# Attention probabilities from 128-column instead of 32-column matmul tiles, with a new instruction order

## The chip, the cores and the metric

The kernel runs on all eight cores of one Trainium2 chip. Each core computes a share of the output rows and nothing is exchanged. The metric is the device time of the slowest core in microseconds (us). Engines are named as in the profile: PE is TensorE (PEld its weight loads), DVE VectorE, ACT ScalarE, POOL GpSimd and SP SyncE, whose queue issues most transfers.

## The reference

One transformer block in float32, on x of 2048 positions by 128 features, with 16 heads of 8 features:

```python
x = x + attention(layernorm(x), Wq, Wkv, Wo)        # causal, max-subtracted softmax
x = x + ffn(layernorm(x), w_gate, w_up, w_down)     # inner width 352
# attention, per head:
sim = where(causal_mask, -max, (q * dh**-0.5) @ k.T)
e   = exp(sim - max(sim, axis=-1))
out = (e @ v) / (sum(e) + 1e-8)
# fp4_linear: x and w are both quantised in blocks of 16 along the last axis
scale = maximum(max(abs(xb)) / 6, 1e-12)
xq = GRID[searchsorted(MID, abs(xb / scale))] * sign(xb) * scale     # eight magnitudes
h  = silu(fp4_linear(x, w_gate)) * fp4_linear(x, w_up);  out = fp4_linear(h, w_down)
```

## The kernel before, in words

Core c owns rows c, c+8, c+16 and so on: 256 rows, in two segments of 128. All cores see the same 2048 keys, padded by the host so that the causal boundary falls alike on each.

**Setup.** The keys come in four chunks of 512. Each chunk, and the core's own rows (block "q"), are normalised, transposed and projected. The projections are split into three bfloat16 parts, so that one bfloat16 matmul over six products of parts gives nearly float32 accuracy. The parts are spread by DMA over the partitions of `QP` (queries) and `KP` (keys): six transfers of 128 KB for each of the five blocks, 30 in all. `POOL_SPREADS` says which are issued from POOL's queue; the others are on SP's.

**Scores.** Rows are handled in groups of 32, four groups a segment, and heads in quads (sets of four). A unit is the four groups of one segment with one quad: eight units. PE computes scores only to get each row's maximum: per bank four matmuls, one for each head, each with 32 stationary columns (the queries) and up to 512 moving ones (the keys), into the four quarters of the partitions; on the diagonal four mask products follow. DVE reduces each bank to a column of `part_max`, and at the unit's end to `neg_max`; POOL splits that in three bfloat16 parts, PE transposes them (`max_T`) and ACT copies them into three spare rows of `QP`. From then on the product of keys and queries is already lower by the maximum.

**Probabilities and PV.** A run is one quad over one segment or both: six runs. For each tile of 128 keys PE computes key by query products (step "prob"), ACT takes the exponential of the bank into one of twelve `probs` tiles, POOL zeroes the masked corner on the diagonal, and PE multiplies by V (step "pv"), again into four quarters of the partitions, 9 stationary columns each (8 features and the sum). When a run's last key tile is in, ACT copies the accumulator (`acc_sb`), PE transposes it (`out_T`), DVE divides.

**The rest.** For each segment: transpose (`attn_T`), output projection, residual, layernorm, quantisation in nine steps (0 to 5 on DVE, 6 to 8 on POOL but for the last segment), gate/up, SiLU, quantisation, down projection, output. The weights are quantised by the same nine steps: four jobs "w", two jobs "wd".

**The order.** `make_orders` plays the whole kernel once at build time with rough costs (`stages`, `STAGES`), ranks (`RANK`) and a patience per engine, and writes a fixed order for each engine. Nothing is decided on the chip: an instruction late on one engine holds all behind it there. `BANK_SHARE` is how many of the seven shared PSUM banks scores and probabilities may hold. Where PE has nothing to do it is given products of the identity (`idle`, the step "warm").

Two tiles need different array shapes. A matmul into 32 partitions uses a quarter of the array's columns, and the rows call it `128*32` (`128*9`, `128*3`); one into all 128 partitions is `128*128`.

Of the kernel before, what the change touches and what calls it, by code (L numbers as in the profile page):

```python
# [94 lines left out]
def quant_engine(job, i):  # L95

    return "pool" if i in POOL_STEPS and not (job[0] in "xh" and job[1] == SEGS - 1) else "vec"
# [7 lines left out]
def score_banks(s):  # L105

    banks = []
    for r in range(GROUPS):
        keys = STRIP * (GROUPS * s + r + 1)
        for n in range(keys // CHUNK):  # L110
            banks.append([(r, n * CHUNK, CHUNK, (n + 1) * CHUNK == keys, n)])
    banks.append([(r, STRIP * (GROUPS * s + r), STRIP, True, PARTS_MAX - 1) for r in range(0, GROUPS, 2)])
    return sorted(banks, key=bank_chunk)
# [6 lines left out]
def prob_subs(run, kt):  # L120

    segs = RUNS[run][0]
    return range(max(segs[0] * SUBS // SEGS, kt), (segs[-1] + 1) * SUBS // SEGS)
# [7 lines left out]
def key_tiles(run):  # L131
    return (RUNS[run][0][-1] + 1) * KEY_TILES // SEGS


def on_diagonal(run, kt):
    return kt >= RUNS[run][0][0] * KEY_TILES // SEGS
# [6 lines left out]

def run_of(s, g):
    return next(i for i, (segs, quad) in enumerate(RUNS) if quad == g and s in segs)

# [5 lines left out]
ISSUE_EACH = 0.016  # L152
LATENCY = 0.2
SAME_ENGINE = 0.1
LOAD_LATENCY = 2.2
DMA_LATENCY = 1.3
# [6 lines left out]
QUANT_US = (0.33, 0.08, 0.12, 0.25, 0.16, 0.16, 0.25, 0.25, 0.25)  # L163
# [1113 lines left out]
```

## Time and profile before

| | us |
|---|---|
| median of 3 runs (lowest, highest) | 117.03 (115.49, 118.12) |
| the profiled execution | 115.82 |
| its span, first to last instruction, slowest core | 114.0 |
| spans of the eight cores | 111.7 to 114.0 |
| PE, DVE, ACT, POOL busy | 100.4, 91.4, 67.3, 60.5 |
| granted TensorE clock, every core | 1.00 |

The span is the time between a core's first and last instruction; the execution is 1.8 us longer. "Busy" for PE is the union of matmuls whose ends are modelled and overlap, so it is nearly full whenever PE has work in a row. What a group of matmuls costs is read from the distance between its start and the next group's. "Idle before" is time in which an engine had no instruction running, and the arrow names what released it. The profile is of core 4.

### The profile page before, as it was taken

Reading aid. Unit: us, or ns where it says so; the run is one execution under the profiler, and the core shown is the slowest. Engines: PE = TensorE matmul, PEld = TensorE weight load, DVE = VectorE, ACT = ScalarE, POOL = GpSimd, SP = SyncE. Lnnn points to the kernel's source line nnn. Section 1 sums busy time; section 2 is a strip of 40 time slices with the busy share of each in tenths; the row PEclk is TensorE's granted clock in tenths of the full one; section 3 lists DMA queues with packets and bytes.
Section 4 is the critical chain, followed back from the end, with each engine's and each line's share of the span. In section 5 each row is a group of like instructions: output and inputs, shape, how many; then the busy total and the mean of one; then the engine's idle time right before and its main releaser. Section 6 shows DMA issues by size and latency. Waiting matters only on the chain.

```text
span 114.0 us, 5370 instructions; the slowest of 8 cores (111.7 to 114.0 us)
## 1 busy us (share of the span) xinstructions
PE 100.4 (88%) x2258; PEld 80.1 (70%) x2258; DVE 91.4 (80%) x283; ACT 67.3 (59%) x149; POOL 60.5 (53%) x182
## 2 busy tenths in 40 slices
PE   2999999919999799799999999977797989969794
PEld 2999879705668677344779558966685778959683
DVE  4849999948889999999999999999826203997940
ACT  3971559525327484389766978679979847002220
POOL 7467459192466892453544354379968860208200
DMA  3895377983740000000000000000000000000001
GB/s 78 213 276 134 97 216 218 225 217 94 189 115 26 6 6 6 3 0 6 0 6 6 0 6 0 9 0 6 9 6 0 9 6 0 6 0 0 0 23 29
DMA packets 5163, 6.39 MB, mean 56 GB/s; under 512 B 635, under 2 KB 4219, under 8 KB 5139
## 3 DMA queue, kind: packets, MB, share of 16 engines
q1 hardware_dynamic: 4563, 4.74, 16.7%
q0 software_dynamic: 288, 0.79, 2.6%
q10 hardware_dynamic: 288, 0.52, 1.5%
q8 instruction: 18, 0.29, 1.1%
q14 instruction: 6, 0.05, 0.1%
HBM read 1.98 MB, written 0.13 MB: 19 GB/s over the span
## 4 chain that ended last, share of the span: by engine, by line
DVE 59%; PE 18%; DMA 10%; POOL 5%; ACT 3%; issue 2%; SPq 2%
DVE part_max L971 27%; DMA x_sb<-x_keys 6%; DMA KP<-parts 4%; PE ps L1107 4%; PE ps L1076 4%; DVE part_max L973 3%; DVE q_a L728 3%; DVE stats L989 3%; DVE q_scale L721 3%; DVE q_m L731 2%; DVE xn L999 2%; POOL probs L800 2%; DVE q_m L733 2%; PE ps L1208 1%; DVE q_scale L723 1%
## 5 line engine op out<-in xcount | busy, mean ns | idle before, releaser
L879 ACT ACTIVATE probs<-ps 128x512 f32<-128x512 f32 (+9 forms) x96 | 39.5, 490 | 7.4 <-PE ps L1128 6.3
L971 DVE TENSOR_REDUCE part_max<-ps 128x1 f32<-128x512 f32 x64 | 39.4, 680 | 2.6 <-PE ps L1112 2.2
L1107 PE MATMUL ps<-KP,QP 128*32 128x512 bf16 (+1 forms) x320 | 31.2, 360 | 2.6 <-DMA KP<-parts 2.4
L1128 PE MATMUL ps<-QP,KP 128*32 128x256 bf16 (+15 forms) x640 | 31.1, 257 | 0.8 <-DVE attn L1024 0.8
L1155 PE MATMUL ps<-probs,V 128*9 128x128 f32 (+15 forms) x640 | 30.2, 257 | 0.4 <-POOL probs L800 0.3
L1076 PE MATMUL ps<-ident_b 128*128 128x128 bf16 x370 | 26.1, 231 | 2.0 <-POOL ident_b L787 2.0
L1076 PEld LDWEIGHTS ps<-ident_b 128*128 128x128 bf16 x370 | 24.2, 105 | 3.7 <-POOL ident_b L787 2.0
L800 POOL TENSOR_SCALAR_AFFINE_SELECT probs<-probs 128x64 f32<-128x64 f32 (+1 forms) x80 | 18.8, 247 | 15.0 <-ACT probs L879 13.6
L1128 PEld LDWEIGHTS ps<-QP,KP 128*32 128x32 bf16 x640 | 18.5, 96 | 4.9 <-DVE attn L1024 1.4
L1155 PEld LDWEIGHTS ps<-probs,V 128*9 128x9 f32 x640 | 17.3, 90 | 3.3 <-POOL probs L800 0.6
L1107 PEld LDWEIGHTS ps<-KP,QP 128*32 128x32 bf16 x320 | 11.5, 95 | 7.0 <-issue 3.3
L931 ACT CAST QP<-ps 3x512 bf16<-3x512 f32 x8 | 4.6, 578 | 8.8 <-PE ps L1183 8.8
L1112 PE MATMUL ps<-strip_mask,ident_b 128*32 128x256 bf16 x128 | 9.7, 273 | 0.0
L735 POOL TENSOR_TENSOR q_a<-q_a,q_m 88x256 f32<-88x256 f32 (+2 forms) x10 | 5.8, 589 | 4.9 <-DVE q_m L733 4.9
L737 POOL TENSOR_TENSOR q_a<-q_a,q_m 88x256 f32<-88x256 f32 (+2 forms) x10 | 5.8, 586 | 0.2
L973 DVE TENSOR_REDUCE part_max<-ps 128x2 f32<-128x512 f32 x8 | 5.5, 682 | 0.4 <-PE ps L1112 0.3
L809 POOL TENSOR_TENSOR rstd<-var_eps,minus_half 128x4 f32<-128x4 f32 (+1 forms) x5 | 5.0, 1001 | 0.4
L895 ACT CAST parts<-qk_rest 128x512 bf16<-128x512 f32 x5 | 3.1, 618 | 3.6 <-POOL qk_rest L673 1.8
L1183 PE MATMUL ps<-ident_b,neg_parts 128*3 128x128 bf16 x32 | 3.1, 218 | 2.3 <-POOL neg_parts L848 1.5
L1018 DVE TENSOR_SCALAR den<-ps 128x4 f32<-128x4 f32 (+1 forms) x6 | 0.9, 154 | 5.1 <-PE ps L1188 5.1
L901 ACT CAST parts<-ps 128x512 bf16<-128x512 f32 x4 | 2.3, 586 | 4.4 <-PE ps L1174 4.4
L673 POOL TENSOR_TENSOR qk_rest<-qk_rest,parts 128x512 f32<-128x512 f32 x2 | 2.5, 1232 | 4.5 <-ACT qk_rest L903 4.5
(106 smaller groups left out, 144.3 us busy)
## 6 DMA issues: line engine op xcount, KB each, us to landing
KP<-parts SPq DMA_DIRECT2D x19, 128.0 KB, 3.3
x_sb<-x_keys SPq DMA_DIRECT2D x3, 256.0 KB, 6.9
QP<-parts SPq DMA_DIRECT2D x5, 128.0 KB, 3.0
KP<-parts POOLq DMA_DIRECT2D x5, 128.0 KB, 3.2
wgu_in<-w_gate_up SPq DMA_DIRECT2D x1, 352.0 KB
wa<-w_attn ACTq DMA_DIRECT2D x1, 256.5 KB, 3.5
x_sb<-x_keys ACTq DMA_DIRECT2D x1, 256.0 KB, 6.8
wd_in<-w_down SPq DMA_DIRECT2D x1, 176.0 KB
```

Source lines behind the costliest of these rows:

```text
L735: ins = unit.tensor_tensor(a, a, m, ALU.add)
L737: ins = unit.tensor_tensor(a, a, m, ALU.subtract)
L800: nc.gpsimd.affine_select(out=newest, in_=newest, compare_op=ALU.is_ge, fill=0.0, base=CORES - 1, pattern=[[0, heads], [CORES, SUB]], chan ...
L809: nc.gpsimd.tensor_tensor(rstd[:, k, 0:t], var_eps[:, k, 0:t], minus_half[:, 0:t], ALU.pow).then_inc(rstd_done, 1)
L879: nc.scalar.activation(probs[:, i % P_RING, 0:n], ps[:, bank_of[step], 0:n], ACT.Exp).then_inc(prob_done, 1)
L971: ins = nc.vector.tensor_reduce(part_max[:, u, r, slot:slot + 1], filled_bank, AX_X, ALU.max)
L973: ins = nc.vector.tensor_reduce(part_max[:, u, 0:GROUPS:2, slot], filled_bank.rearrange("p (a w) -> p a w", w=w), AX_X, ALU.max)
L1076: pe.matmul(ps[:, ACC_BANK, OWN:OWN + P], ident_b[:], ident_b[:], start=True, stop=True, skip_group_check=True)
L1107: mm = pe.matmul(ps[GROUP * h:GROUP * (h + 1), slot, col:col + w], QP[:, 2 * g + k, head, sub * SUB:(sub + 2) * SUB], KP[:, 2 * g + k, k0: ...
L1112: mm = pe.matmul(ps[GROUP * h:GROUP * (h + 1), slot, col - STRIP:col], ident_b[:, 0:GROUP], strip_mask[:], start=False, stop=True, skip_gr ...
L1128: mm = pe.matmul(tile[c:c + GROUP, k * w:(k + 1) * w], KP[:, pair, kt * P + c:kt * P + c + GROUP], QP[:, pair, :, subs.start * SUB:subs.st ...
L1155: mm = pe.matmul(ps[rows:rows + DH + 1, ACC_BANK, end - n:end], V1[:, kt, g * QUAD + h, :], probs[:, i % P_RING, h % heads * n:(h % heads ...
```

## The change

The product of keys and queries for a probability tile used four matmuls of 32 stationary columns for each pair of heads; it now uses one of 128 (L1128 before, L1177 after). Output, moving operand and arithmetic are the same.

The tables behind the order are new. Runs are written as (first group, end group, quad); they cover the same work, with the last two in swapped order, and the eight units with them. The first two quads' accumulators go to their own places in `acc_sb`, so that the transposition of their outputs need not come before the next run's drain. The planner's costs are changed, it charges 0.11 us on PE between steps of a list it calls narrow (scores, PV, the maxima and the probabilities) and others and stays on one side while it can, it counts instruction fetches, score banks may be three instead of two, and the quantisation of weights waits until unit 5 has its maximum. Chunk 2's split moves from POOL to DVE, step 6 of the "w" jobs and steps 6 to 8 of "wd" too. Ten transfers are on POOL's queue instead of six.

```diff
-RUNS = [((0,), 0), ((0,), 1), ((0, 1), 2), ((0, 1), 3), ((1,), 0), ((1,), 1)]
-UNITS = [(s, g) for segs, g in RUNS for s in segs]
+RUNS = [(0, 4, 0), (0, 4, 1), (0, 8, 2), (0, 8, 3), (4, 8, 1), (4, 8, 0)]
+UNITS = [(max(lo, s * GROUPS), min(hi, (s + 1) * GROUPS), g) for lo, hi, g in RUNS for s in range(SEGS)
+         if lo < (s + 1) * GROUPS and hi > s * GROUPS]
 SETUPS = ("q", *range(CHUNKS))
-SPLIT_ON_VEC = ("q", 0, 1)
-POOL_STEPS = (6, 7, 8)
+SPLIT_ON_VEC = ("q", 0, 1, 2)
+WEIGHTS_BEHIND = len(UNITS) - 3
+POOL_JOBS = {"w": (7, 8), "wd": (), "x": (6, 7, 8), "h": (6, 7, 8)}
 
 ACT_LOADS = (1,)
-POOL_SPREADS = (("q", 1), (0, 2), (0, 5), (1, 1), (2, 1), (2, 2))
+POOL_SPREADS = (("q", 1), (0, 2), (1, 0), (1, 1), (2, 0), (2, 1), (2, 2), (2, 5), (3, 2), (3, 3))
...
-BANK_SHARE = {"score": 2, "prob": 5}
+BANK_SHARE = {"score": 3, "prob": 5}
...
-        return after("load_wf", extra=LOAD_LATENCY)
+        return after("load_wf", extra=LOAD_LATENCY) + after("max", WEIGHTS_BEHIND, by="vec")
...
-PATIENCE = {"pe": 0.13, "act": 0.58, "vec": 0.03, "pool": 0.19, "sp": 0.07, "dma": 0.0}
-
-RANK = {"score": -5.81, "max": -20.66, "ffn": 6.82, "weights": 41.99, "setup": (-15.0, -14.0, -13.0, -12.0, -11.0), "proj_v": 5.9,
-        "pv_lag": -0.43}
+PATIENCE = {"pe": 0.21, "act": 1.02, "vec": 0, "pool": 0.51, "sp": 0.25, "dma": 0}
+
+RANK = {"score": -8.55, "max": -16.57, "ffn": -0.84, "weights": 41.19, "setup": (-14.78, -14.64, -19.55, -13.56, -5.82),
+        "proj_v": 6.38, "pv_lag": -21.45}
...
+def narrow(step):
+
+    return step[0] in ("score", "pv", "max_T", "prob")
...
-                choices.append((max(ready, clock[eng]), rank(step), ready, step))
+                other = SWITCH_US if eng == "pe" and narrow(step) != in_narrow else 0.0
+                choices.append((max(ready, clock[eng]) + other, rank(step), ready, step))
             if choices:
+
+                if eng == "pe":
+                    urgent = [c for c in choices if c[1] < URGENT]
+                    same = [c for c in choices if narrow(c[3]) == in_narrow and c[3][0] != "warm" and c[0] <= clock[eng] + STAY_US]
+                    choices = urgent or same or choices
...
-                        for c in range(0, P, GROUP):
-                            mm = pe.matmul(tile[c:c + GROUP, k * w:(k + 1) * w], KP[:, pair, kt * P + c:kt * P + c + GROUP],
-                                           QP[:, pair, :, subs.start * SUB:subs.stop * SUB],
-                                           start=(k == 0), stop=True, skip_group_check=True)
+                        mm = pe.matmul(tile[:, k * w:(k + 1) * w], KP[:, pair, kt * P:(kt + 1) * P],
+                                       QP[:, pair, :, subs.start * SUB:subs.stop * SUB],
+                                       start=(k == 0), stop=True, skip_group_check=True)
```

PE in the middle of the scores (the last two-segment run). Before, L1107 is scores, L1128 probabilities, L1155 PV:

```order
L1107 MATMUL ps<-KP,QP 32x512 x4
L1128 MATMUL ps<-QP,KP 32x384 x4
L1155 MATMUL ps<-probs,V 9x240 x4
L1107 MATMUL ps<-KP,QP 32x512 x4
L1128 MATMUL ps<-QP,KP 32x352 x8
L1107 MATMUL ps<-KP,QP 32x512 x4
L1155 MATMUL ps<-probs,V 9x224 x4
```

The same place after; L1157 is scores, L1177 probabilities, L1204 PV:

```order
L1157 MATMUL ps<-KP,QP 32x512 x4
L1177 MATMUL ps<-QP,KP 128x320
L1157 MATMUL ps<-KP,QP 32x512 x4
L1177 MATMUL ps<-QP,KP 128x288
L1204 MATMUL ps<-probs,V 9x224 x4
L1204 MATMUL ps<-probs,V 9x208 x4
L1157 MATMUL ps<-KP,QP 32x512 x4
```

The first number of a shape is the stationary columns. Before, all shapes here are narrow; after, each probability step stands 128 wide between narrow ones. In PE's whole order the shape changes between narrow and 128 wide 20 times from the first to the last score before and 94 times after, and 10 and 42 times from the last score to the last PV.

PE at the first scores, with the semaphores each waits for. Before:

```order
L1107 MATMUL ps<-KP,QP 32x512 [waits ones_copied,ones_set,qk_spread_0,consts_ready,qk_spread_2_0,qp_cleared,shared_drained_vec,qk_spread_2_q,qk_spread_q]
L1107 MATMUL ps<-KP,QP 32x512 x3
L1112 MATMUL ps<-strip_mask,ident_b 32x256 x4
L1174 MATMUL ps<-xn_T,wa 128x512 [waits shared_drained_act]
L1107 MATMUL ps<-KP,QP 32x512 [waits shared_drained_act]
```

After:

```order
L1157 MATMUL ps<-KP,QP 32x512 [waits qk_spread_0,ones_copied,qk_spread_2_0,ones_set,qk_spread_1,consts_ready,qk_spread_2_1,qp_cleared,shared_drained_vec,qk_spread_2_q,qk_spread_q]
L1157 MATMUL ps<-KP,QP 32x512 x3
L1162 MATMUL ps<-strip_mask,ident_b 32x256 x4
L1157 MATMUL ps<-KP,QP 32x256 [waits shared_drained_act]
L1157 MATMUL ps<-KP,QP 32x256 x3
```

`qk_spread_1` and `qk_spread_2_1` are chunk 1's spreads: the first score now waits for them too.

PE behind the last PV. Before (L1229 and L1235 transpose weights, L1188 is `out_T`, L1192 `attn_T`, L1195 the output projection, L1208 gate/up):

```order
L1155 MATMUL ps<-probs,V 9x16 x4
L1229 MATMUL ps<-ident,wgu_in 128x88 x8
L1188 MATMUL ps<-ident,acc_sb 128x128
L1235 MATMUL ps<-ident,wd_in 88x128 x4
L1208 MATMUL ps<-wgu_T,fxq_T 128x176 x2
L1192 MATMUL ps<-ident,attn 128x128
L1208 MATMUL ps<-wgu_T,fxq_T 128x176 x2
L1195 MATMUL ps<-wa,attn_T 128x128
```

After (L1237 `out_T`, L1241 `attn_T`, L1248 the transposition of the quantised x, L1244 the output projection, L1257 gate/up):

```order
L1204 MATMUL ps<-probs,V 9x16 x4
L1237 MATMUL ps<-ident,acc_sb 128x128
L1241 MATMUL ps<-ident,attn 128x128
L1248 MATMUL ps<-ident,fx 128x128
L1244 MATMUL ps<-wa,attn_T 128x128
L1257 MATMUL ps<-wgu_T,fxq_T 128x176 x4
```

The weights' transposes now stand earlier, among the last PV products, and segment 0's gate/up behind segment 1's output projection.

## Rows read from the trace of the kernel before

**Rows 1.** The page: busy us (share of the span) and instructions.

```profile
PE 100.4 (88%) x2258; PEld 80.1 (70%) x2258; DVE 91.4 (80%) x283; ACT 67.3 (59%) x149; POOL 60.5 (53%) x182
```

**Rows 2.** Busy time by stage; columns in the first row.

```profile
core 4: us, PE busy (x) PEld busy (x) DVE busy (x) ACT busy (x) POOL busy (x), PEclk, DMA share, GB/s
36.80:74.30 37.50, 35.64 (x1004) 25.87 (x1000) 37.09 (x73) 26.77 (x65) 18.69 (x81) 1.00 0.02 4
74.30:93.20 18.90, 15.48 (x608) 12.73 (x596) 11.20 (x48) 15.88 (x42) 16.19 (x46) 1.00 0.02 5
```

**Rows 3.** The chain of waits: start, length (us), engine and line.

```profile
19.95 4.88 DMA KP<-parts
...
25.27 0.40 PE ps L1107 x4
...
37.70 7.17 DVE part_max L971 x12
...
74.30 0.17 DVE neg_max L979
...
75.61 0.76 DVE q_a L728 x2
...
93.14 0.23 PE ps L1155 x8
...
94.86 0.84 PE ps L1208 x4
...
97.07 0.21 DVE x L1032
...
98.90 0.29 DVE fx L1042
```

**Rows 4.** PE's timeline at the early scores: start, length, instruction.

```profile
29.38 0.28 PE L1112 MATMUL ps<-strip_mask,ident_b 128*32 128x256 bf16 x4
29.60 0.34 PE L1076 MATMUL ps<-ident_b 128*128 128x128 bf16 x3
29.87 0.40 PE L1107 MATMUL ps<-KP,QP 128*32 128x512 bf16 x4
30.20 0.68 PE L1076 MATMUL ps<-ident_b 128*128 128x128 bf16 x9
30.81 0.40 PE L1107 MATMUL ps<-KP,QP 128*32 128x512 bf16 x4
```

**Rows 5.** PE's timeline, later.

```profile
46.88 0.33 PE L1183 MATMUL ps<-ident_b,neg_parts 128*3 128x128 bf16 x3 [0.85 <-POOL neg_parts L848]
...
67.19 0.22 PE L1183 MATMUL ps<-ident_b,neg_parts 128*3 128x128 bf16 x1
...
71.31 0.48 PE L1107 MATMUL ps<-KP,QP 128*32 128x512 bf16 x4
71.53 0.48 PE L1128 MATMUL ps<-QP,KP 128*32 128x256 bf16 x8
71.75 0.56 PE L1155 MATMUL ps<-probs,V 128*9 128x176 f32 x8
72.04 0.48 PE L1107 MATMUL ps<-KP,QP 128*32 128x512 bf16 x4
...
72.78 0.37 PE L1107 MATMUL ps<-KP,QP 128*32 128x256 bf16 x4
...
83.69 0.22 PE L1128 MATMUL ps<-QP,KP 128*32 128x32 bf16 x8
83.75 0.37 PE L1155 MATMUL ps<-probs,V 128*9 128x112 f32 x8
```

**Rows 6.** ACT's timeline after the scores.

```profile
78.52 4.90 ACT L879 ACTIVATE probs<-ps 128x512 f32<-128x512 f32 x11
```

**Rows 7.** The issues on SP's queue: ns min/median/max, first and last start.

```profile
L763 SPq DMA_DIRECT2D KP<-parts x19: 546/598/1251, 15.4 to 32.7; - x19
```

More of the change, by code:

```diff
@@ L120, in prob_subs @@
 def prob_subs(run, kt):
-    segs = RUNS[run][0]
-    return range(max(segs[0] * SUBS // SEGS, kt), (segs[-1] + 1) * SUBS // SEGS)
+    lo, hi, _ = RUNS[run]
+    return range(max(2 * lo, kt), 2 * hi)
 def prob_width(run, kt):
@@ L206, in stages @@
         u, j = a
[L207 to L208 removed]
+        bank = score_banks(u)[j]
+        return ("pe", 0.215 + 0.107 * sum(diag for *_, diag, _ in bank)), ("vec", 0.62)
     if kind == "pv":
[L210 removed]
+        return ("pe", QUAD * max(prob_width(*a) / 2400, 4 * ISSUE_EACH)),
     if kind == "prob":
@@ L393, in rank, with instructions @@
     return RANK["setup"][block_no(a[0])]
+def instructions(step):
+    kind, *a = step
+    if kind == "score":
+        pieces = score_banks(a[0])[a[1]]
+        return 2 * QUAD * (len(pieces) + sum(diag for *_, diag, _ in pieces))
+    if kind == "prob":
+        return 4*heads_at_once(a[0], a[1])
+    if kind == "max_T":
+        return 2 * (UNITS[a[0]][1] - UNITS[a[0]][0])
+    return {"pv": 4 * QUAD, "warm": 2 * WARM_STEP}.get(kind, 12)
+def narrow(step):
+    return step[0] in ("score", "pv", "max_T", "prob")
 def make_orders():
@@ L457, in make_orders @@
         start, eng, step = best
+        if eng == "pe":
+            in_narrow = narrow(step)
         open_tasks[eng] = [o for o in open_tasks[eng] if o[1] != step]
         task = step, eng
+        if eng == "pe":
+            executed += instructions(step)
+            start = max(start, asked.get(executed // FETCHED, 0.0) + FETCH_US)
+            asked.setdefault((executed + ASKED_AT) // FETCHED, start)
         orders[eng].append(step)
@@ L963, in _ @@
                     i = score_no[step]
-                    bank = score_banks(UNITS[u][0])[j]
-                    r, _, w, _, slot = bank[0]
+                    bank = score_banks(u)[j]
+                    w, count = bank[0][2], len(bank)
+                    maxima = part_max[:, u].rearrange("p r n -> p (r n)")
+                    slots = [(r - UNITS[u][0]) * PARTS_MAX + n for r, _, _, _, n in bank]
                     vec.wait_ge(score_filled, i + 1)
@@ L1186, in _ @@
                         pe.wait_ge(acc_drained, a[0] + 1)
-                        for i in range(len(RUNS[a[0]][0])):
-                            mm = pe.transpose(bank[:, i * P:(i + 1) * P], acc_sb[:, i], ident[:])
+                        for i, s in enumerate(segs_done(a[0])):
+                            mm = pe.transpose(bank[:, i * P:(i + 1) * P], acc_sb[:, RUNS[a[0]][2], s * P:(s + 1) * P], ident[:])
                     elif kind == "attn_T":
```

153 lines of the change are left out of this document (79 added, 74 removed), and 3 rows, old and new, of the table QUANT_US.

## The prediction

> **What bounds the kernel now.** I read the page's shares, then busy time by stage, then the chain of waits, then PE's timeline, because only the last shows what a matmul costs beside its neighbours. The shares [rows 1], PE 88% and DVE 80%, are too even to decide. By stage they do [rows 2]. From 36.8 to 74.3 us DVE is busy 37.1 of 37.5 us, and the chain [rows 3] runs through its score reductions: twelve take 7.17 us, 0.598 each. The program has 72 banks of scores, 43.1 us; with 8 final maxima of 0.17 (1.4) and the outputs drained in that stretch (four, about 1.6 in all) 46.1 us. From 74.3 to 93.2 ACT is busiest, 15.9 of 18.9 us: its exponentials run without a gap, eleven in 4.90 us [rows 6]. From the end of the last PV at 93.36 everything is a serial tail. PE is "busy" 35.6 of 37.5 us in the DVE stage, but its matmuls overlap, so this is no price; I price PE by the distance between starts.
>
> **What PE's work costs.** In [rows 5] four score products of 32 stationary columns, 512 moving, start 0.22 us before the next group, and so do eight probability products of 256. Four column tiles run side by side: 512 columns at 2.4 GHz are 0.213 us (the granted clock is 1.00 throughout [rows 2]). The eight PV matmuls of 176 take 0.29. Even eight probability products of only 32 columns take 0.06 us (83.69 to 83.75), 7.5 ns each: issue doesn't bound the narrow form, columns do. A 128-wide product has the array to itself: nine of 128 columns take 0.50 us [rows 4]. Two of 256 columns are then 0.21 us, **the same as the eight narrow ones they replace**. For the narrowest tiles two wide products may cost up to 0.11 against 0.06, which I leave out. The reshaping removes three of four probability matmuls and, by itself, no time.
>
> The Trainium skill would make more of it ("TensorE: Matmul & The Clock Gate", Part 1): starts are never closer than about 25 ns, however few the columns. By that the eight products of a narrow tile would cost at least 0.20 us and the change would save some 0.09 us on each of 42 tiles, an estimated 3.9 us of PE. The row at 83.69 has 7.5 ns, so the trace disagrees.
>
> **What it adds: changes of shape.** [Rows 4] show three. Four masks of 256 columns (0.107 us) start at 29.38, the 128-wide product after them at 29.60: 0.11 too much. Three wide products (0.16) stand before the next narrow one, 0.27 later: 0.11. Nine (0.50) take 0.61: 0.11. Before, scores, probabilities and PV are all narrow and follow each other free. After, every visit to the probabilities is entered and left. Counting shapes in PE's order gives 20 changes between first and last score before and 94 after; between last score and last PV, 10 before and 42 after.
>
> That a change of tiling mode drains the array is what the Trainium skill states too ("TensorEngine Tiling (Array Packing)", Key Properties). By that rule the clusters decide the cost, not the instruction count; the trace agrees, with 0.11 us each.
>
> **First to last score.** PE before: scores 15.4, masks 3.3, probabilities 8.6, PV 7.7, transposes of the maxima 1.5, projections 1.7, keep-warm products 1.8, outputs 0.4: 40.4, and 20 x 0.11 = 2.2: 42.6 us. It took 47.5, 25.27 to 72.78 [rows 3, 5], at DVE's pace; PE had 4.9 to spare. A check where PE has no slack: from 67.19 to 72.04 the columns sum to 4.88, elapsed is 4.85 [rows 5]. After: 38.1 (1.0 fewer warm products, 1.1 of PV and probabilities pushed behind the last score, 0.2 of outputs) and 94 x 0.11 = 10.3: **48.4 us against DVE's 45.0** (three drains fewer). The two are not even in time: to the 35th bank PE needs 20.3 and DVE 21.4; from there on PE 28.1 and DVE 23.6. The first part goes at the old pace: 32 banks took 21.6 us (25.27 to the transposes at 46.88), so 35 take 21.4 (bare DVE) to 23.6, and I take 22.9. The second takes 28.1 and 0.9 for waits. The planner now allows three score banks in flight instead of two, which lets PE run ahead where it is fast and nothing where it is slow.
>
> **Setup.** The first bank of scores is now one that reads chunk 1, so 18 spreads must have landed instead of 12. Chunk 1's were issued right behind; SP takes 0.6 us for one [rows 7] and has nine of K before the first score instead of seven, the rest being on POOL's queue. Bounds: 0 (the transfers of both were under way together) and 1.2 us (two issues). I take 0.8, as the last needed one already took 4.88 us on full DMA engines [rows 3]. POOL's four added issues stand before the first maxima and the chunk 3 split, where it waited anyway. First score 26.1, last 26.1 + 22.9 + 28.1 + 0.9 = 78.0, **+5.2**.
>
> **Last score to last PV.** Before: PE 14.9 us of work in 20.4, at ACT's pace. After PE has what was pushed back (1.1), the weight transposes (1.0) that used to follow, and 3.5 us more of changes (42 for 10): 20.5 us. ACT by [rows 6] needs about 0.08 us a tile and 0.83 ns a column (eleven tiles, 4672 columns): 13.2 us for the last two runs, 2.9 for what is left of run 3, 1.5 of casts and copies, 1.4 for transposed weights: 19.0. PE is again the slower; with 0.5 of waits 21.0. Last PV ends at 99.0 instead of 93.36, **+5.6** in all. The weight quantisation on DVE all falls here: 12 instructions that used to fill its wait before the scores, and 10 taken from POOL. A wide one of 88x256 costs 0.38 [rows 3], so 22 cost at most 8.4; four are short and some narrower, I take 6.5. With two output drains (1.0) and the 11.2 busy of before [rows 2] DVE has 18.7 us in a stretch of 21. PE's length is the cover; without it segment 0's feed-forward slips and takes the tail's gain with it. POOL is rid of ten instructions and its masks queue behind fewer.
>
> **Tail.** Before, after the last PV, PE transposed the gate/up weights, ACT copied them, and the first gate/up of segment 0 (0.84) stood ahead of segment 1's attention transpose [rows 3]; x was added at 97.07 and normalised at 98.90, 5.5 us after 93.36. Now the weights are done; x follows after some 2.2 us, but two halves of segment 0's gate still stand on DVE before the norm, which comes 4.3 after. **-1.2**, bounds 0 and -1.5. The 15 us behind it are alike.
>
> **Sum:** +5.6 - 1.2 = +4.4 on the profiled execution's own 115.8: 120.2. That execution lies 1.2 below the median of the three runs (117.03); halfway between, **120.8 us**.
>
> **Rivals.** *The change of shape costs nothing here* (faster). If a wide product's weights come in while PE waits for a bank anyway, PE needs 38.1 to the last score and DVE's 45.0 bind, 1.1 sooner; setup +0.8; then ACT's 19.0 and 0.5 of waits against 20.4, -0.9; tail -1.2: -2.4, so 114.0 on the same footing. For it: PE had idle time. Against: nothing in [rows 4] is hidden. It decides when a change costs under 0.073 us, where PE's sum to the last score meets DVE's. 0.15.
> *Partly covered* (no change). At 0.08 us effective, PE needs 45.6 and 1.4 of waits to the last score (-0.5), the last stretch stays at 20.4 since ACT and PE meet there, setup +0.8, tail -1.2: -0.9, 115.5. For it: ACT and PE lie close in the last stretch. 0.20.
> *Ping-pong* (slower still). PE's order is fixed; each bank that waits for ACT or DVE now stops the slowest engine. Before, 4.9 us of waits were lost to the last score; the same again on PE's 48.4 adds some 4: 125. 0.12.
> My forecast has 0.53.
>
> **Numbers.** A measurement of this kernel can tell about 2% (2.3 us) from no change. The forecast's own range is 118 to 123.5 (0.02 us per change either way is 2.7). With the partly covered case, half of the fast one and most of ping-pong: 115 to 125. Faster 0.15, within 2% 0.20, slower 0.65.
>
> **What would show it.** In the changed kernel's profile: 0.11 us more than the columns at each change between L1177 and its neighbours; DVE's reductions with idle time before them that ends on PE, from about the 35th bank; the last final maximum near 79 us instead of 74.3; a chain of waits through PE rather than through the reductions; ACT waiting for probability products in the last stretch. Wrong would be: reductions still back to back and the last maximum at 74 or before; a first score after 27; the norm of segment 1 more than 5 us behind the last PV.

## The result and the profile after

The changed kernel took 122.33 us (median of 4 runs), the kernel before beside it 117.58 us (4 runs). The ratio is **1.048, 95% interval 1.032 to 1.064: slower**. In some executions of any of these kernels the cores of a die are some per cent slower (132.12 us once for the changed kernel, 121.36 once for the one before); every ratio here leaves those out, so it isn't the quotient of the two medians. The profiled execution took 122.15 us, its span on core 1 119.9 us.

The page of the changed kernel, shares, a group of DVE and one of ACT (last column: idle time before them, and what ended it), then the chain by line:

```profile
PE 108.5 (90%) x1733; PEld 70.8 (59%) x1733; DVE 97.2 (81%) x295; ACT 67.9 (57%) x148; POOL 56.0 (47%) x174
...
PE 63%; DVE 19%; DMA 8%; POOL 3%; ACT 2%; issue 2%; SPq 2%; POOLq 0%
PE ps L1177 17%; PE ps L1204 16%; PE ps L1157 13%; DVE part_max L1022 5%; DMA x_q<-x_own 4%; PE ps L1127 4%; DMA KP<-parts 3%; DVE xn L1050 3%; PE ps L1162 2%; DVE stats L1040 2%; SPq L813 2%; PE ps L1272 2%; PE ps L1223 2%; PE ps L1232 1%; PE ps L1237 1%
...
L1022 DVE TENSOR_REDUCE part_max<-ps 128x1 f32<-128x512 f32 (+1 forms) x72 | 45.4, 684 | 6.4 <-PE ps L1162 3.3
L931 ACT ACTIVATE probs<-ps 128x512 f32<-128x512 f32 (+9 forms) x96 | 40.1, 488 | 11.4 <-PE ps L1177 9.4
```

PE has 525 matmuls fewer than in [rows 1] and is busy 8 us longer. In the chain [rows 3] had the reductions; now it is PE that everything follows, with probabilities, PV and scores in turn, and the reductions and the exponentials both wait for it.

By stage, the changed kernel on core 1: first score to 35th reduction, to the last maximum, to the last PV, and behind it; columns in the first row. The last row is a stretch of the setup:

```profile
core 1: us, PE busy (x) PEld busy (x) DVE busy (x) ACT busy (x) POOL busy (x), PEclk, DMA share, GB/s
26.70:49.52 22.82, 22.65 (x455) 13.07 (x455) 21.50 (x40) 11.78 (x28) 10.69 (x38) 1.00 0.21 55
49.52:78.76 29.24, 28.80 (x429) 11.80 (x430) 25.15 (x46) 20.02 (x45) 10.40 (x51) 1.00 0.01 2
78.76:99.81 21.05, 20.61 (x444) 13.32 (x444) 18.12 (x76) 17.78 (x47) 14.40 (x41) 1.00 0.02 4
99.81:119.90 20.09, 16.13 (x203) 14.81 (x202) 13.35 (x65) 3.74 (x12) 4.72 (x12) 1.00 0.03 7
8.80:12.20 3.40, 3.40 (x29) 3.04 (x27) 3.20 (x18) 0.97 (x2) 2.38 (x4) 0.50 0.48 129
```

In the first stage DVE is full and PE too. From the 35th bank on DVE works 25.2 of 29.2 us and PE 28.8: against [rows 2] the two have changed places. The last PV ends at 99.81 instead of 93.36.

PE's timeline in the second stage (start, length, instruction; `128*128` is the wide form):

```profile
53.50 0.40 PE L1157 MATMUL ps<-KP,QP 128*32 128x512 bf16 x4
53.83 0.35 PE L1177 MATMUL ps<-QP,KP 128*128 128x416 bf16 x1
54.11 0.59 PE L1204 MATMUL ps<-probs,V 128*9 128x240 f32 x8
54.52 0.40 PE L1157 MATMUL ps<-KP,QP 128*32 128x512 bf16 x4
54.73 0.29 PE L1162 MATMUL ps<-strip_mask,ident_b 128*32 128x256 bf16 x4
54.96 0.34 PE L1177 MATMUL ps<-QP,KP 128*128 128x384 bf16 x1
```

A score bank followed by masks starts 0.21 us before them, but 0.33 before a wide product (53.50 to 53.83). The masks, 0.107 of columns, stand 0.23 before one (54.73 to 54.96). The wide product of 416 columns (0.173) stands 0.28 before PV. Each entry and each exit costs 0.11 to 0.12 us, and nothing covers it here.

### The profile page after: what moved, and what is told of

Same layout as the page of the kernel before. It is cut to its first block, busy times and chain, and to the rows that moved or that the text cites. A ratio compares the mean times of both kernels' runs of the same rounds, so it can differ in the third digit from the quotient of the medians.

```text
span 119.9 us, 4313 instructions; the slowest of 8 cores (117.7 to 119.9 us)
## 1 busy us (share of the span) xinstructions
PE 108.5 (90%) x1733; PEld 70.8 (59%) x1733; DVE 97.2 (81%) x295; ACT 67.9 (57%) x148; POOL 56.0 (47%) x174
## 4 chain that ended last, share of the span: by engine, by line
PE 63%; DVE 19%; DMA 8%; POOL 3%; ACT 2%; issue 2%; SPq 2%; POOLq 0%
PE ps L1177 17%; PE ps L1204 16%; PE ps L1157 13%; DVE part_max L1022 5%; DMA x_q<-x_own 4%; PE ps L1127 4%; DMA KP<-parts 3%; DVE xn L1050 3%; PE ps L1162 2%; DVE stats L1040 2%; SPq L813 2%; PE ps L1272 2%; PE ps L1223 2%; PE ps L1232 1%; PE ps L1237 1%
## 5 line engine op out<-in xcount | busy, mean ns | idle before, releaser
L1022 DVE TENSOR_REDUCE part_max<-ps 128x1 f32<-128x512 f32 (+1 forms) x72 | 45.4, 684 | 6.4 <-PE ps L1162 3.3
L1157 PE MATMUL ps<-KP,QP 128*32 128x512 bf16 (+1 forms) x320 | 28.4, 362 | 2.6 <-DMA KP<-parts 2.6
L1177 PE MATMUL ps<-QP,KP 128*128 128x256 bf16 (+15 forms) x160 | 25.8, 260 | 0.3 <-DVE part_max L1022 0.3
L1127 PE MATMUL ps<-ident_b 128*128 128x128 bf16 x325 | 23.9, 235 | 2.0 <-POOL ident_b L837 2.0
L1204 PE MATMUL ps<-probs,V 128*9 128x128 f32 (+15 forms) x640 | 24.0, 258 | 0.0
L1177 PEld LDWEIGHTS ps<-QP,KP 128*128 128x128 bf16 x160 | 10.5, 97 | 16.8 <-DVE part_max L1022 6.4
L1204 PEld LDWEIGHTS ps<-probs,V 128*9 128x9 f32 x640 | 11.7, 90 | 7.2 <-issue 3.9
L1157 PEld LDWEIGHTS ps<-KP,QP 128*32 128x32 bf16 x320 | 9.2, 95 | 8.7 <-issue 4.4
L881 POOL DMA_DIRECT2D KP<-parts x9 | 4.9, 549 | 1.5 <-ACT parts L951 1.4
L1223 PE MATMUL ps<-xn_T,wa 128*128 128x512 f32 (+1 forms) x10 | 5.3, 636 | 0.0
L1050 DVE TENSOR_SCALAR xn<-x_sb,mean_var,rstd 128x128 f32<-128x128 f32 x16 | 4.4, 342 | 0.9 <-POOL rstd L859 0.9
L787 POOL TENSOR_TENSOR q_a<-q_a,q_m 88x256 f32<-88x256 f32 (+2 forms) x8 | 4.8, 608 | 0.3 <-DVE q_a L785 0.3
L1227 PEld LDWEIGHTS ps<-wa,xn_T 128*128 128x128 f32 x32 | 4.0, 192 | 1.4 <-issue 1.2
```

Source lines behind the costliest of these rows:

```text
L881: pool.dma_start(dst[r:MAX_ROW:PRODUCTS], parts[:, block_no(b), which[r]]).then_inc(qk_spread_2[b], 16)
L1022: ins = nc.vector.tensor_reduce(maxima[:, slots[0]:slots[-1] + 1:slots[-1] - slots[0] or 1], pieces, AX_X, ALU.max)
L1050: nc.vector.tensor_scalar(xn[:, n, t], tokens[:, t], mean_var[:, n, t, 0:1], rstd[:, n, t:t + 1], ALU.subtract, ALU.mult).then_inc(xn_done, 1)
L1127: pe.matmul(ps[:, ACC_BANK, OWN:OWN + P], ident_b[:], ident_b[:], start=True, stop=True, skip_group_check=True)
L1157: mm = pe.matmul(ps[GROUP * h:GROUP * (h + 1), slot, col:col + w], QP[:, 2 * g + k, head, GROUP * r:GROUP * (r + 1)], KP[:, 2 * g + k, k0: ...
L1177: mm = pe.matmul(tile[:, k * w:(k + 1) * w], KP[:, pair, kt * P:(kt + 1) * P], QP[:, pair, :, subs.start * SUB:subs.stop * SUB], start=(k ...
```

## The experiments

To compare whole kernels I give medians over the eight cores of the profiled execution: of the first score and of the span, and between them the differences of the medians at which the last maximum was ready and the last PV ended. "Changes" are PE's changes between narrow and 128 wide: first score to 35th bank / to last score / to last PV. Steps of the planner that issue nothing are left out; the expectations count some of them in (96 and 12 for 94 and 10). Ratios are to the kernel before on the same chip.

| kernel | changes | first score | to last maximum | to last PV | behind it | span | ratio (95%) |
|---|---|---|---|---|---|---|---|
| before | 18/2/10 | 23.8 | 49.2 | 18.9 | 20.5 | 112.4 | 1 |
| the changed kernel | 32/62/42 | 24.8 | 52.2 | 21.1 | 20.4 | 118.5 | 1.048 (1.032-1.064) |
| 1 narrow products, changed order | 8/2/6 | 24.6 | 46.5 | 18.9 | 20.1 | 110.1 | 0.983 (0.972-0.993) |
| 2 wide products, order of before | 46/56/66 | 23.6 | 54.2 | 21.5 | 19.8 | 119.1 | 1.063 (1.052-1.073) |
| 3 wide, gathered order | 18/14/12 | 24.5 | 49.7 | 21.4 | 25.5 | 121.1 | 1.094 (1.086-1.102) |
| 4 narrow, gathered order | 12/4/12 | 24.5 | 49.6 | 20.3 | 26.1 | 120.5 | 1.063 (1.049-1.078) |
| 5 wide in the first two runs | 32/2/6 | 24.4 | 46.7 | 19.3 | 20.5 | 110.9 | 0.983 (0.975-0.991) |
| 6 wide in the last two runs | 8/2/38 | 24.4 | 46.4 | 20.4 | 20.2 | 111.3 | 0.995 (0.990-1.000) |
| 7 narrow, chunk 0 first | 12/0/8 | 22.5 | 47.3 | 30.8 | 21.0 | 121.6 | 1.070 (1.061-1.079) |
| 8 narrow, norm first | 8/2/6 | 24.5 | 46.4 | 18.9 | 22.9 | 112.7 | 1.009 (1.004-1.014) |
| 9 narrow, two score banks | 12/2/6 | 24.5 | 47.4 | 18.5 | 20.2 | 110.4 | 0.995 (0.990-0.999) |
| 10 narrow, new ranks | 12/0/6 | 22.1 | 47.1 | 18.4 | 20.3 | 107.9 | 0.968 (0.959-0.976) |

### What a change of shape costs by itself

A stretch on PE alone before the first transposes of the kernel before, groups of 128 moving columns in turn:

```diff
+            def group(width, cols):
+                for c in range(0, P, width):
+                    pe.matmul(ps[c:c + width, ACC_BANK, OWN:OWN + cols], ident_b[:, c:c + width], ident_b[:, 0:cols], ...)
+            for pattern in ([(32, 128)] * 12, [(128, 128)] * 12, [(32, 128), (128, 128)] * 8,
+                            [(32, 128), (128, 128), (128, 128), (128, 128)] * 6, [(64, 128)] * 12,
+                            [(64, 128), (128, 128)] * 8, [(64, 128), (32, 128)] * 8, ...
```

> The kernel before with a measuring stretch on PE ahead of its real work (about 15 us more in all, which delays the rest): products of the identity in groups of four 32-column, two 64-column or one 128-column matmul, first each form alone, then alternating. Theory (a change costs a fixed 0.11 us, as it drains the array): 128 moving columns cost 0.055 us a group alone in each form; alternating 32 and 128, 0.165 each; one narrow group and three wide 0.22 + 0.22; 64 against 128 and 64 against 32 cost the same 0.11, as those are modes too; with 32 moving columns the change costs 0.11 again. Rival (what costs is the exposed weight load, of 32 or 64 columns less than of 128): the change into a narrow form is cheaper than the one into a wide form, and 64 against 32 cheaper than 32 against 128.

PE by pattern on core 4, each row a pattern from its first start to the next one's: twelve wide; eight times four narrow and one wide; six times four narrow and three wide; eight times two of 64 and one wide; eight times two of 64 and four of 32. Then with 32 moving columns: three times four narrow and one wide; the same four times, at the lower clock; twelve groups of four narrow ones:

```profile
core 4: us, PE busy (x), PEclk, DMA share, GB/s
7.25:8.03 0.78, 0.78 (x21) 1.00 1.01 341
8.03:10.68 2.65, 2.65 (x42) 1.00 0.71 193
10.68:13.34 2.66, 2.66 (x43) 1.00 0.00 2
14.04:16.72 2.68, 2.68 (x30) 1.00 0.03 6
16.72:19.39 2.67, 2.67 (x49) 1.00 0.00 0
19.39:20.14 0.75, 0.75 (x22) 1.00 0.00 0
20.41:21.56 1.15, 1.15 (x22) 0.50 0.00 0
21.57:22.05 0.48, 0.48 (x49) 0.50 0.00 0
```

Read the lengths; the counts take in neighbours that overlap. A lone wide product takes 0.065. Eight pairs take 2.65, 0.332 each, where their columns are 2 x 0.053: 0.225 for two changes, **0.113 us each**. With three wide ones between, a round is 0.443, columns 0.213: 0.230 for two, so the size of the cluster is free. 64 against 128 costs the same (0.335), and 64 against 32 too (0.334): it is the change, not the width. Nor is it the columns: with 32 moving ones a pair takes 0.25 where the columns are 0.027, again 0.11 a change. At a granted clock of 0.50 a pair takes 0.287; with 0.053 for its columns at 1.2 GHz, 0.12 is left for a change, so the price hardly follows the clock. The rival in my expectation, an exposed weight load that grows with the columns loaded, falls with this: the change into a narrow form isn't much cheaper, and 64 against 32 costs what 32 against 128 does. On core 0 the pattern of 64 against 32 began later and met a granted clock of 0.63: 3.32 instead of 2.67 us.

### The wide product and the order, apart

Experiment 1 puts the four narrow matmuls back into the changed kernel and leaves its order:

```diff
-                        mm = pe.matmul(tile[:, k * w:(k + 1) * w], KP[:, pair, kt * P:(kt + 1) * P], ...)
+                        for c in range(0, P, GROUP):
+                            mm = pe.matmul(tile[c:c + GROUP, k * w:(k + 1) * w], KP[:, pair, kt * P + c:kt * P + c + GROUP], ...)
```

> The changed kernel with four 32-column matmuls per pair again, in the same order on every engine. Theory (changes of shape make PE the bound): PE's shape changes fall from about 94 to 12 up to the last score and from 42 to 6 behind it, 118 fewer or 13 us of PE. PE then needs some 39.5 us from first to last score, under DVE's 45, so DVE sets the pace again: last maximum near 73.5 us, last PV near 93, span about 113, a ratio to the kernel before of 0.98 to 1.00. Rival (the new order or the moved work is what costs, the shapes are hidden): the time stays where the changed kernel's is, ratio 1.04 to 1.05.

Experiment 2 makes the opposite edit in the kernel before, with its order.

> The kernel before with the 128-column matmul alone, order unchanged. Theory: 104 changes up to the last score and 66 behind it, against 24 and 10; PE needs 40.4 + 11.4 = 51.8 us to the last score and about 21 behind it: last score near 78, last PV near 99.5, tail as before, ratio 1.05 to 1.06, slower than the changed kernel by 0 to 1 us. Rival (the new order costs): ratio 1.00. Rival (ping-pong on top): over 1.08.

Narrow products in the changed order give 0.983: 8.4 us less of span than the same order with wide ones, and faster than before. Wide products in the old order give 1.063, 6.8 us more. So the wide product is the loss, in either order, and **the new order by itself is a gain** of some 2.3 us. Its interval, 0.972 to 0.993, lies below 1, but doesn't make out a full 2%. The span of 110.1 us is also 3 us shorter than the 113 that I had expected. Experiment 1 on core 1, the first three stages:

```profile
24.56:47.07 22.51, 21.12 (x557) 13.69 (x557) 21.28 (x39) 11.53 (x28) 10.44 (x38) 1.00 0.21 58
47.07:71.00 23.93, 23.50 (x634) 16.50 (x634) 23.76 (x46) 19.72 (x46) 10.59 (x53) 1.00 0.02 4
71.00:89.86 18.86, 17.27 (x632) 14.01 (x620) 17.49 (x75) 16.94 (x45) 13.40 (x38) 1.00 0.02 4
```

Beside the rows of the changed kernel: the first stage 0.3 us shorter, the second 5.3, the third 2.2. DVE is full again in the second, 23.8 of 23.9. The order's own gain lies in the first stage, 22.5 us here against 25.1 before: DVE's drains of outputs (0.9 us) and a step of the weights (0.4) are no longer there, and its waits are 0.9 shorter, its reductions 0.5. The later first score takes 0.8 of it back.

### Where the changes cost and where not

Experiment 5 uses the wide product in the first two runs only (24 changes more, all before the 35th bank), experiment 6 in the last two only (32 more, all behind the last score):

```diff
+                        width = P if run < 2 else GROUP
+                        for c in range(0, P, width):
```

> The changed kernel's order with the wide product in the first two runs alone, narrow ones in the other four. All of its extra changes of shape (24: 34 instead of 10) then lie between the first and the 35th bank, where DVE sets the pace. Theory (a change costs 0.113 us on PE, and the kernel only where PE has no slack): nothing is added. The time equals that of the all-narrow kernel in this order, 0.98 to 0.985 of the kernel before; the 35th reduction still starts 22.5 us after the first score and the last maximum is ready 46.5 us after it. Rival (each change costs the kernel the same, wherever it is: the all-wide kernel's 8.4 us over its 120 extra changes, 0.07 each): 24 x 0.07 = 1.7 us, a ratio of 0.995 to 1.00.

> The changed kernel's order with the wide product in the last two runs alone, behind the last score: 32 extra changes of shape there and none before. Theory (PE sets the pace behind the last score): first score to last maximum as with narrow products everywhere, 46.5 us; last maximum to last PV 21.0 instead of 18.9 us, as in the all-wide kernel; the stretch behind it 20.1 to 20.5; ratio 0.998 to 1.005. Rival (what the all-wide kernel lost there, 2.2 us, was work pushed behind the last score by the slow stretch before it): 19.0 to 19.5 us and a ratio of 0.985.

Experiment 5 on core 2, first two stages, then experiment 6 on core 4, the third:

```profile
24.47:47.30 22.83, 22.54 (x461) 13.05 (x461) 21.51 (x40) 11.79 (x28) 10.68 (x38) 1.00 0.20 56
47.30:71.21 23.91, 23.48 (x634) 16.56 (x634) 23.74 (x46) 19.70 (x46) 10.59 (x53) 1.00 0.01 3
```

```profile
70.75:91.11 20.36, 19.73 (x440) 12.74 (x430) 17.98 (x77) 17.09 (x45) 13.97 (x40) 1.00 0.01 3
```

In the first stage PE's busy time rises from 21.1 to 22.5, up to the stage's length, and the stage lengthens by 0.3 us: 24 changes, 2.7 us of PE, almost all taken up by its slack. The ratio is the same 0.983. The median span is 0.8 us longer, though: on single cores the third stage, where nothing is wide, takes 18.9 to 20.0 us instead of 18.9, and the run doesn't show why. Behind the last score 32 changes, 3.6 us, lengthen the stage by 1.5: PE had been idle for 1.6 us there and now is for 0.6, and some changes fell into its waits unseen. That is between the theory (2.1) and the rival (0.1 to 0.6). The changed kernel has four more changes in this stage, 0.45 us at full price, and lengthens it by 2.2; the rest of the 0.7 between the two wasn't traced. In the second stage 60 changes, 6.8 us, cost 5.3. The difference, 1.5, is slack that PE had there. Its busy time in experiment 1 (23.5 of 23.9) hides most of it, as the ends of matmuls are modelled. With the last stage's 2.2 that is 7.5 of the 8.4 us; the rest is spread over setup, first stage and tail.

### Fewer changes by gathering

Experiment 3 tells the planner that a probability step is wide, so that its rule gathers them (44 changes instead of 136); experiment 4 builds the same order with narrow products:

```diff
-    return step[0] in ("score", "pv", "max_T", "prob")
+    return step[0] in ("score", "pv", "max_T")
```

> The changed kernel with one word taken out: the planner no longer counts the probabilities among the narrow steps, so it gathers them. Matmuls stay 128 wide. Changes fall from 96 to 32 up to the last score and from 42 to 12 behind it. Theory: PE needs 38.1 + 3.5 = 41.6 us to the last score, under DVE's 45; last maximum near 74, last PV 93.5, ratio 0.98 to 1.00. Rival (a wide product costs time by itself, whatever its neighbours): 1.03 to 1.05 as in the changed kernel. Rival (longer rows of probabilities wait for ACT on the five banks and starve DVE): reductions with idle time before them ended by PE although PE has few changes, ratio 1.01 to 1.03.

> The order of the planner that was told to gather the probability products, but built with narrow products, so that the gathered order costs no change of shape for them. It separates the order's own cost from that of the wide form. With wide products that kernel's cores took (medians) 49.7 us from first score to last maximum, 21.4 to the last PV and 25.5 behind it, the all-narrow kernel in the changed order 46.5, 18.9 and 20.1. Theory (the order is at fault: segment 0's quantisation stands before the last output's division on DVE, and 18 probability products stand in a row): the stretch behind the last PV stays at 25, the scores take 46.5 and the last stretch 19.5 to 20.5, so about 4 us over the kernel before, a ratio of 1.03 to 1.04. Rival (the wide form is at fault, through its changes and the lower clock in the tail): the tail is back at 20.5 and the ratio at 0.98 to 0.99.

I expected experiment 3 to win the loss back; at 1.094 it was the slowest of all. Experiment 4 shows that most of it isn't the wide product's doing: with 16 changes fewer and narrow products the same order has nearly the same stages and a ratio of 1.063, far over the 0.983 of experiment 1. The median spans of the two are 0.7 us apart. Their slowest cores differ by more, 123.5 and 120.7 us, and so do the ratios, 1.094 and 1.063, whose intervals don't meet: the wide product still costs something here. It also corrects my expectation of 46.5 us to the last maximum: 49.6, as DVE now quantises weights between reductions (3.2 us). Behind the last PV, DVE in experiment 3, core 3:

```profile
97.11 0.34 DVE L1103 SCALAR_TENSOR_TENSOR th<-th,ps 128x176 f32<-128x176 f32 x1 [5.72 <-ACT th L958]
...
100.30 0.24 DVE L781 TENSOR_SCALAR q_m<-q_a 128x176 int32<-128x176 int32 x1
100.45 0.15 DVE L1069 TENSOR_SCALAR den<-ps 128x4 f32<-128x4 f32 x1
...
102.40 0.29 DVE L1083 TENSOR_TENSOR x<-ps,x_q 128x128 f32<-128x128 f32 x1 [1.19 <-PE ps L1244]
```

DVE stands idle for 5.72 us, then does 3.3 us of segment 0's gate and quantisation, and the division of the last output (L1069), whose input was there at 97.42, only behind them. x comes 6.6 us after the last PV (6.9 in experiment 4) instead of 2.9. So x is 3.7 to 4.0 us late by the fixed order, not by the change's price. The stretch behind the last PV is 5.4 and 6.0 us longer, and the rest goes with the clock: in both runs every core had stretches at a granted clock of 0.50 there. In experiment 4 the two cores with the shortest took 24.7 and 24.8 us behind the last PV, four others 26.1 to 26.5. Core 2, one of those four:

```profile
100.70:107.60 6.90, 6.50 (x53) 6.17 (x51) 3.57 (x22) 0.74 (x2) 2.17 (x5) 0.51 0.00 0
```

### The setup, the norm, the third bank

Experiment 7 changes one rank in experiment 1, so that chunk 0 is set up first and the first bank needs it alone: `"setup": (-14.78, -14.64, -19.55, ...)` becomes `(-14.78, -14.64, -14.0, ...)`.

> The all-narrow kernel in the changed order with one rank changed (that of chunk 1's setup, -19.55 to -14.0), so that chunk 0 is set up and spread first and the first bank of scores reads chunk 0 alone, as in the kernel before. Against the all-narrow kernel there (first score at 24.6 in the median of the cores, 0.8 us later than in the kernel before). Theory (the first bank waits for twelve spreads instead of eighteen): first score 0.8 us sooner, and since DVE's reductions follow from there without a gap, the end 0.5 to 0.8 sooner, a ratio of 0.975. Rival (the start was not what is waited for: DVE later waits for chunk 1 or 2 instead): no gain behind the 35th bank, 0.98 to 0.985.

The first score comes 2.1 us sooner and the last maximum 1.2, and then all is lost: the last PV ends 10.7 us later than in experiment 1. The same rank changed the order of everything behind. PE in experiment 7, core 3 (in brackets the wait and what ended it):

```profile
82.26 0.41 PE L1238 MATMUL ps<-ident,acc_sb 128*128 128x128 f32 x2 [0.85 <-ACT acc_sb L937]
85.51 1.05 PE L1285 MATMUL ps<-ident,wd_in 128*88 128x128 f32 x4 [2.85 <-DVE wd_in L789]
86.50 0.94 PE L1178 MATMUL ps<-QP,KP 128*32 128x160 bf16 x32
```

The down weights' transposes now stand ahead of probabilities, and DVE is not done with those weights. These two waits are 3.7 of the 11.9 us by which the stage is longer; in it the granted clock was 0.69 from 80 to 90 us as well, and I haven't apportioned the rest. So the start is about 2 us later when chunk 1 is set up first, but the run does not price the edit by itself.

Experiment 8 keeps DVE free for segment 1's norm:

```diff
-                choices = [c for c in choices if c[0] <= soon + URGENT_PATIENCE * (c[1] < URGENT)]
+                choices = [c for c in choices if c[0] <= soon + 0.7 * (c[3] == ("f_norm", SEGS - 1))]
```

> The all-narrow kernel in the changed order, with the planner made to keep DVE free for segment 1's normalisation instead of a half of segment 0's gate. In the all-narrow kernel the norm starts at 95.29, 0.55 us after its input could be there (POOL's 93.95 + 0.59, and 0.2), behind a 0.33 and a 0.34 of the gate. Theory (the two gate halves are what made the step from x to norm longer than forecast): the norm starts 0.5 us sooner. What it does to the end is open: -0.5 (0.978) if segment 0's rest still fits into waits, up to +1.5 (0.995) if its second half, 13 steps of 0.2 to 0.35 us that now stand behind segment 1's gate-up input, delays segment 1's own quantisation.

DVE in experiment 8, core 1, then in experiment 1, core 1:

```profile
94.28 0.35 DVE L1093 TENSOR_SCALAR fx<-x,f_mean_var,f_rstd 128x128 f32<-128x128 f32 x1 [0.19 <-POOL f_rstd L906]
...
106.10 0.29 DVE L1113 TENSOR_TENSOR y_sb<-ps,x 128x128 f32<-128x128 f32 x1 [1.10 <-PE ps L1273]
110.23 0.29 DVE L1113 TENSOR_TENSOR y_sb<-ps,x 128x128 f32<-128x128 f32 x1 [3.83 <-PE ps L1273]
```

```profile
95.29 0.34 DVE L1093 TENSOR_SCALAR fx<-x,f_mean_var,f_rstd 128x128 f32<-128x128 f32 x1
...
105.18 0.29 DVE L1113 TENSOR_TENSOR y_sb<-ps,x 128x128 f32<-128x128 f32 x1
107.66 0.29 DVE L1113 TENSOR_TENSOR y_sb<-ps,x 128x128 f32<-128x128 f32 x1 [1.94 <-PE ps L1273]
```

From x (92.43 and 92.72) the norm comes 1.85 us later instead of 2.57: 0.7 sooner, as the theory said. But the second output ends 2.6 us later. Segment 0's second half was pushed behind segment 1's, and it is now the last. The ratio, 1.009, lies above the 0.978 to 0.995 that I had allowed. The gate halves before the norm do delay it, and they stand there rightly.

Experiment 9 sets `BANK_SHARE` for scores from 3 back to 2 in experiment 1.

> The all-narrow kernel in the changed order, with two score banks in flight instead of three in the planner. The order differs little (by the planner's own costs the last maximum is 1.0 us later, the end 0.6). It prices the third bank, which the prediction put at nothing where PE is slow. Theory (with narrow products PE is faster than DVE, and the third bank lets it fill DVE's waits): the last maximum 0.5 to 1.5 us later after the first score than in the three-bank kernel (46.5 there), ratio 0.985 to 0.995. Rival (DVE is fed without a gap either way): 46.5 and 0.98.

The last maximum comes 47.4 instead of 46.5 us after the first score, ratio 0.995. All 0.9 us are lost before the 35th bank, where the order also has four more changes of shape, and the next stage is 0.4 shorter: the span is only 0.3 us longer. So up to 0.9 us is what the third bank brings where PE is faster than DVE, and the run doesn't separate it from the order that goes with it.

### A version faster than both

> Narrow products everywhere, and new ranks and patience for the planner of the changed kernel: chunk 0 is set up before chunk 1, as in the run whose first score came 2.1 us sooner, but among such tables the one whose order is shortest by the planner's own costs. Those costs give 111.8 us here, 113.3 for the narrow kernel in the changed order, 122.8 for the one with only chunk 0's rank moved and 122.2 for the gathered order; the chip gave spans of 110.1, 121.6 and 120.5 (medians of the cores) for the last three. Theory (the planner's own clock ranks orders rightly to within 2 us): spans about 108.5 to 109.5, first score at 22.5 to 24, a ratio of 0.96 to 0.975 to the kernel before. Rival (it says nothing below 2 us, since its costs leave out what orders differ in): 0.975 to 1.00.

The edit is in the planner's tables alone, narrow products as in experiment 1:

```diff
-PATIENCE = {"pe": 0.21, "act": 1.02, "vec": 0, "pool": 0.51, "sp": 0.25, "dma": 0}
+PATIENCE = {"pe": 0.15, "act": 1.26, "vec": 0.02, "pool": 0.64, "sp": 0, "dma": 0}
-RANK = {"score": -8.55, "max": -16.57, "ffn": -0.84, "weights": 41.19, "setup": (-14.78, -14.64, -19.55, -13.56, -5.82), "proj_v": 6.38, "pv_lag": -21.45}
+RANK = {"score": -5.08, "max": -30.09, "ffn": -2.93, "weights": 11.04, "setup": (-73.18, -25.68, -17.11, -15.23, -14.56), "proj_v": 0.81, "pv_lag": -82.68}
```

**0.968, interval 0.959 to 0.976**: 111.37 us against 115.49. Experiment 10 on core 5, by stage:

```profile
22.81:46.49 23.68, 23.29 (x570) 15.04 (x570) 22.94 (x47) 13.65 (x32) 12.62 (x45) 1.00 0.29 85
46.49:69.91 23.42, 22.91 (x652) 17.26 (x656) 23.32 (x43) 19.46 (x49) 11.09 (x54) 1.00 0.01 3
69.91:88.25 18.34, 16.32 (x599) 13.35 (x588) 16.61 (x72) 16.03 (x39) 12.41 (x34) 1.00 0.02 4
```

The early start is kept (first score at 22.1 in the median), the stage at DVE's pace is 0.6 us longer than in experiment 1, the one behind it 0.5 shorter. The planner's costs had put the spans at 111.8, and at 113.3, 122.8, 122.2 and 116.6 for experiments 1, 7, 4 and 8; the chip gave 107.9, 110.1, 121.6, 120.5 and 112.7. They rank all five rightly, though they are up to 3.9 us too high; the spans of experiment 10 are 0.6 us under the 108.5 at the edge of my theory.

## Why the prediction came out as it did

**The price of a change: as predicted.** 0.11 from [rows 4]; alone it measured 0.113, and the size of the cluster doesn't matter. The Trainium skill ("TensorEngine Tiling (Array Packing)", Key Properties) states that changing the tiling mode drains the array. The measured stretch agrees, with 0.11 us each time.

**The wide product saves nothing: held.** The change's only saving, three of four instructions, brought nothing on PE's way: experiment 1 with its 2213 matmuls is 8.4 us faster than the same order with 1733. The prediction's argument against the estimate of 3.9 us saved, that narrow products start much closer than that estimate took them to, is borne out: twelve groups of four with 32 columns took 0.48 us in the measured stretch, 10 ns each, at a granted clock of 0.50.

**First to last score: 51.9 us predicted, 50.6 measured; last score to last PV: 21.0 predicted, 22.6 measured.** The changed kernel on core 1, from the first score to the last, from the 35th reduction to the last score, and from there to the last PV:

```profile
26.70:77.26 50.56, 49.95 (x863) 24.14 (x867) 45.20 (x80) 30.96 (x69) 20.87 (x87) 1.00 0.10 26
49.52:77.26 27.74, 27.30 (x408) 11.07 (x412) 23.69 (x42) 19.18 (x42) 10.18 (x50) 1.00 0.01 2
77.26:99.81 22.55, 22.11 (x473) 14.05 (x462) 19.58 (x79) 18.61 (x48) 14.61 (x42) 1.00 0.01 4
```

The way from the first score to the last PV is 73.1 us, 72.9 predicted, but two errors cancel in it, and that is luck. The first 35 banks took 22.8 (22.9). From there to the last score it was 27.7 instead of 28.1 and 0.9 for waits: PE waited 0.4. Behind the last score PE is busy 22.1 us, not 20.5, with 0.4 of waits, DVE 19.6 (18.7), ACT 18.6 (19.0). So PE is the slower there, as forecast, and its sum is the term that was too small, by 1.6; which item of it wasn't traced. The mechanism held: PE is full to the last PV, in both stretches. Experiment 5 shows that the sum in two parts was needed, as the first 24 changes cost 0.3 us. Experiment 6 shows that the price can't be multiplied through behind the last score either: 32 changes cost 1.5 us, not their full 3.6, because part fell into PE's waits.

**Setup: the term was mis-sized.** 0.8 taken; the profiled execution has 26.70 - 25.27 = 1.4, above the upper bound of 1.2. In the medians of the cores it is 1.1, inside it. Core 1 was the last to start scores; a granted clock of 0.50 from 8.8 to 12.2 us lies before them. Whether the clock made the whole of the 1.9 us by which it trails the median wasn't tested.

**Tail: the step failed.** -1.2 was predicted, with the norm 4.3 us after the last PV. It is 0.55 us in the profiled spans (20.64 before, 20.09 after) and 0.2 in the median of each core's own stretch (20.4, 20.1). The norm came 5.4 us after the last PV, past the 5 that the prediction named as wrong. DVE behind the last PV in the changed kernel, core 1:

```profile
102.67 0.29 DVE L1083 TENSOR_TENSOR x<-ps,x_q 128x128 f32<-128x128 f32 x1 [1.34 <-PE ps L1244]
...
103.62 0.34 DVE L1103 SCALAR_TENSOR_TENSOR th<-th,ps 128x176 f32<-128x176 f32 x1
...
104.62 0.33 DVE L1103 SCALAR_TENSOR_TENSOR th<-th,ps 128x176 f32<-128x176 f32 x1
104.98 0.34 DVE L1106 SCALAR_TENSOR_TENSOR hg<-th,ps 128x176 f32<-128x176 f32 x1
105.24 0.34 DVE L1093 TENSOR_SCALAR fx<-x,f_mean_var,f_rstd 128x128 f32<-128x128 f32 x1
```

x came 2.9 us after the last PV, not 2.2: the copies, the transposes and the division follow one another with 0.2 to 0.3 between. From x to the norm are 2.6 us instead of the 2.1 forecast, the gate halves among them. f_rstd (POOL, 103.90 + 0.59) was there 0.7 earlier. Experiment 8 confirms that the halves delay the norm by 0.7, and shows why the predicted gain couldn't be had by moving them. Before, the norm came 5.5 us after the last PV: at the norm nearly nothing was gained. What the tail did gain lies behind it, 14.65 us where there were 15.1 (14.6 to 14.8 on the eight cores, 14.7 to 15.2 before), in the part that the prediction took to be alike. So the sign of the term was right for another reason than the one given.

**The sum.** +1.4 and +5.0 to the last PV, -0.55 behind it: +5.9 on the span, +6.3 on the execution (122.15 against 115.82), where +4.4 was predicted. The 1.5 us of the difference in span are the setup term (0.6), the tail (0.65) and 0.2 of the middle. On the cores whose granted clock was 1.00 the spans were 117.7 to 118.3. That they lie by the 118.4 of the forecast is luck too: it started from the slowest core of before, and from the median of the cores, 112.4, to theirs, 118.5, the change cost 6.1.

**The rivals.** "The change of shape costs nothing" and "partly covered" fall with experiments 1 and 2. Partial cover exists: nearly whole where DVE sets the pace, in part where PE still waits for ACT. "Ping-pong" had its place in the last stage at most; PE's waits to the last maximum were 0.6 us. That the third bank would bring nothing with the wide product wasn't tested; with narrow ones it brings 0.9 us at most.

## What to carry to other kernels

Price a matmul form by the distance between starts and by what stands beside it: fewer, wider instructions bring nothing where columns bind, and one product of another shape among its neighbours costs two changes. Multiply the changes only by the stages in which that engine has no slack: here 24 cost 0.3 us, 60 cost 5.3 and 32 cost 1.5. Where a planner writes a fixed order, one rank moves everything behind it, so read the last stage of the new order before crediting the first, and separate "what is built" from "in which order" with both crossings.

## What the runs showed of the hardware

- A change between 64 and 32 columns costs PE the same 0.11 us as one to 128, and at a granted clock of 0.50 still 0.12.
- In the measured stretch the granted clock fell from 1.00 to 0.50, 2.4 to 1.2 GHz, on all eight cores, at 18.2 us on the first and 20.9 on the last, though PE had alternated between shapes without an idle moment in the profile. On core 4:

```profile
20.30:27.00 6.70, 6.70 (x120) 0.50 0.01 2
```

- Stretches at 0.50 came on single cores in the changed kernel too (core 1 in the setup, as shown above). Cores 6 and 7 had one behind the last PV and took 20.9 and 21.0 us there, the cores without one 20.1 to 20.2. Experiment 10 had none on any core in its profiled execution. What sets them off was not settled.
